# A transformer layer in one launch: last attention chunk reordered, last weight decision joined early, two junk matmuls gone

**Profile.** How to read it: one execution, slowest core, us unless ns; L and a number is a source line. 1 busy time by engine, 2 the same in 40 slices (tenths; PEclk the granted TensorE clock), 3 DMA queues, 4 the chain that set the end, 5 groups by cost and what they waited for, 6 DMA issues and landing times.

```text
span 180.9 us, 3800 instructions; the slowest of 8 cores (178.5 to 180.9 us)
## 1 busy us (share of the span) xinstructions
PE 170.7 (94%) x1474; PEld 115.5 (64%) x1474; DVE 135.5 (75%) x270; ACT 127.9 (71%) x213; POOL 56.1 (31%) x65
## 2 busy tenths in 40 slices
PE   7989899999999999999999999999999999999960
PEld 7964545765444454578685566948889889664630
DVE  2479677958995768986999678979799689980160
ACT  2988999798799677496889687676994698521000
POOL 2237042999102433781422531022113000000080
PEclk9999999999999999999999999999999999999996
DMA  5999916003364203470221180225000000000033
GB/s 92 276 294 313 353 76 232 0 4 105 127 232 136 100 0 101 147 279 4 62 62 58 53 355 4 79 101 232 4 0 4 0 0 4 4 4 0 4 120 121
DMA packets 5127, 18.70 MB, mean 103 GB/s; under 512 B 624, under 2 KB 880, under 8 KB 3952
## 3 DMA queue, kind: packets, MB, share of 16 engines
q1 hardware_dynamic: 4960, 18.35, 30.3%
q10 hardware_dynamic: 144, 0.02, 0.1%
HBM read 17.32 MB, written 1.05 MB: 102 GB/s over the span
## 4 chain that ended last, share of the span: by engine, by line
PE 68%; ACT 8%; DMA 6%; POOL 4%; DVE 4%; issue 4%; SPq 2%; DVEq 0%; ACTq 0%; POOLq 0%
PE main L441 14%; PE main L597 12%; PE main L501 10%; PE sc_ps L597 10%; PE main L756 8%; DMA raw<-w_v 6%; PE sc_ps L441 3%; PE sc_ps L756 3%; POOL kd_region L1417 2%; PE main L419 2%; DVE kvq_up L1128 2%; ACT att_h L790 2%; PE main L569 2%; SPq L333 1%; POOL tmp L1433 1%
## 5 line engine op out<-in xcount | busy, mean ns | idle before, releaser
L501 PE MATMUL main<-xto_region,kvq_up 128*128 128x512 f16 x84 | 18.4, 379 | 0.0
L597 PE MATMUL main<-pre_v,gate_region 128*128 128x256 f16 x96 | 14.4, 272 | 0.5 <-DVE h L1382 0.4
L756 PE MATMUL main<-stacks,att_h 128*128 128x512 f16 x66 | 14.7, 379 | 0.0
L1552 POOL TENSOR_TENSOR xa<-xa,u_sb 128x512 f32<-128x512 f32 x3 | 3.8, 1269 | 34.5 <-DVE u_sb L1409 34.4
L597 PE MATMUL main<-pre_v,kvq_up 128*128 128x256 f16 x96 | 14.4, 273 | 0.0
L1128 DVE SCALAR_TENSOR_TENSOR kvq_up<-raw,w_scale,kvq_up 128x2048 f16<-128x2048 f32 (+2 forms) x7 | 11.9, 1726 | 3.1 <-ACT kvq_up L790 3.1
L501 PEld LDWEIGHTS main<-xto_region,kvq_up 128*128 128x128 f16 x84 | 8.2, 100 | 9.4
L597 PE MATMUL sc_ps<-pre_v,kvq_up 128*128 128x256 f16 x80 | 12.0, 273 | 0.0
L597 PE MATMUL sc_ps<-pre_v,gate_region 128*128 128x256 f16 x80 | 12.0, 272 | 0.0
L1433 POOL TENSOR_TENSOR tmp<-kd_region,tmp 128x512 f16<-128x512 f32 x7 | 9.4, 1355 | 7.2 <-ACT tmp L790 5.2
L441 PE MATMUL main<-wu_region,xto_region 128*128 128x512 f16 x48 | 11.0, 380 | 0.1
(11 more groups left out here) (226 smaller groups left out, 435.1 us busy)
## 6 DMA issues: line engine op xcount, KB each, us to landing
raw<-w_gate SPq DMA_DIRECT2D x2, 1024.0 KB, 5.8
raw<-w_up SPq DMA_DIRECT2D x2, 1024.0 KB, 5.0
xa<-x_pre SPq DMA_DIRECT2D x2, 512.0 KB, 7.2
raw<-w_v SPq DMA_DIRECT2D x2, 512.0 KB, 10.5
xb<-x_own SPq DMA_DIRECT2D x1, 1024.0 KB, 13.6
raw<-w_q SPq DMA_DIRECT2D x1, 1024.0 KB, 15.7
raw<-w_u SPq DMA_DIRECT2D x1, 1024.0 KB, 7.6
raw<-w_o SPq DMA_DIRECT2D x1, 1024.0 KB, 4.9
```

Of the source, the lines that this page charges most:

```text
L501: last = nc.tensor.matmul(ps[:], weight(m, s, c)[:, g * P:(g + 1) * P], a[w][:, c, :], start=(c == 0 and n == 0), stop=(c == DC - 1 and n ...
L597: last = nc.tensor.matmul(ps[:, i * HALF:(i + 1) * HALF], weight(m, w, c)[:, cc * P:(cc + 1) * P], x2t[part][:, cc, tok], start=(part == 0 ...
L756: last = nc.tensor.matmul(ps[:, a:b], h_t[s][:, c, tile(t)], weight("down", w, c)[:, a:b], start=(c == 0 and n == 0), stop=(c == FC - 1 an ...
L1552: nc.gpsimd.tensor_tensor(x2[:, t, a:b], x2[:, t, a:b], u_sb[:, t, a:b], ALU.add).then_inc(pool_final, 1)
```

**Starting point.**

| What | Value |
|---|---|
| time, median of 3 runs | 186.01 us (183.52 to 186.41) |
| profiled execution, its own time | 182.76 us |
| its span on the slowest core | 180.9 us (cores: 178.5 to 180.9) |
| busy: TensorE (PE), VectorE (DVE), ScalarE (ACT), GpSimd (POOL) | 170.7, 135.5, 127.9, 56.1 us |
| mean granted TensorE clock, by core | 0.989 to 0.999 of full speed |
| chain of waits, early: "DMA raw<-w_v" | from 5.38 us, for 11.49 us |

**Reference program.**

```python
def attention(x):                        # x: (4, 1024, 512), 16 heads of 32, blocks of 64 tokens
    q, k, v, u = split(x @ W_qkvu.T, 4)
    q, k = silu(q), silu(k)              # per head from here
    for each block:                      # linear attention with a decay per head
        o = (q * q_decay) @ kv + ((q @ k.T) * diag_decay) @ v
        kv = block_decay * kv + (k * k_decay).T @ v
    o = u * (o * rsqrt(mean(o * o) + 1e-6))
    return o @ W_out.T

def ffn(x):                              # inner width 1408
    g, u = (x @ gate_w.T) * gate_s, (x @ up_w.T) * up_s
    return ((silu(g) * u) @ down_w.T) * down_s

x = x + attention(layernorm(x))
x = x + ffn(layernorm(x))
```

**Change tried.**

- At the start, the two junk matmuls ahead of w_k's norm (`WARM_NEXT`) go. The high part of the second transposed x tile is made by ScalarE (`x_high`) and no longer by VectorE, and w_k's last high part is made within `powers("k")`.
- In the chunk loop, ScalarE copies o of a chunk before u of the next. In the last chunk, TensorE makes the transposes of the second gated chunk inside `wo(0)`, `wo(1)` right behind it, and the last chunk's `from_chunk` and the third gated transposes between the two passes of u's last tile. VectorE and ScalarE follow in that order.
- The squares of gate2 and up2 and the norm that needs them come later: behind the x2 splits, and behind hidden step 2 instead of 0.
- Of the down product, piece 1 takes its last tile first and looks at its end. Piece 2 does its first block (block 8) with two terms before it waits for the last look. Only the third term, for all three blocks, is left inside a branch, and the other two blocks follow behind the join.

```diff
@@ -113,7 +113,7 @@
 GT_AT, WO_AT, RES_AT, X2_AT = 1, 3, 3, 6
 GT_SPLIT_AT = 0
 
-FFN_NORMS = {0: "gu2", 12: "down"}
+FFN_NORMS = {2: "gu2", 12: "down"}
 
 FFN_SQUARES = {0: ("down0",), 4: ("down2",), 8: ("down1",)}
 FFN_HIGHS = {5: ("gate2",), 7: ("up2",), 13: ("down0",), 15: ("down1",), 17: ("down2",)}
@@ -139,7 +139,7 @@
 H_RING, HIGH_LAG, LOW_LAG = 4, 2, 3
 
 
-WARM_FIRST, WARM_NEXT, WARM_LAST = 22, 2, 3
+WARM_FIRST, WARM_LAST = 22, 3
 
 
 def build_program(nc, x_own, x_pre, w_in, w_down_s, small_in, out):
@@ -617,14 +617,13 @@
                 te.wait_ge(freed["fl"], i + 1)
                 some = te.value_load(lossy[0:1, i:i + 1], min_val=0, max_val=1)
                 before = turn[0], dict(last_of), dict(uses)
-                first, second = (exact, general) if i < len(LOOKS) - 1 else (general, exact)
-                with te.If(some == 0 if first is exact else some != 0):
-                    first()
+                with te.If(some == 0):
+                    exact()
                 turn[0] = before[0]
                 last_of.clear(), last_of.update(before[1])
                 uses.update(before[2])
                 with te.Else():
-                    second()
+                    general()
 
             def keep_warm(n):
 
@@ -636,7 +635,6 @@
             te.wait_ge(cst_ready, 1)
             normed_transposes("xp", xa, 0, xn_ready, 1)
             normed_transposes("xp", xa, 1, xn_ready, 2)
-            keep_warm(WARM_NEXT)
             norms("k")
             keep_warm(WARM_LAST)
             two_tiles_of_k()
@@ -704,20 +702,22 @@
                     g_transposes(0)
                 if c == 3:
                     weights_ready(te, "o")
-                    wo(0)
-                    token_major("u", xto, NT - 1, "u")
-                    g_transposes(1)
+                    wo(0, lambda: g_transposes(1))
+                    wo(1)
 
                     te.wait_ge(freed["sc"], 2 * NT)
                     last_use = [last_of[(turn[0] + n) % NMAIN] for n in range(NMAIN)]
                     last_of.clear(), last_of.update(enumerate(last_use, HPG))
                     ring[:] = score + [ring[(turn[0] + n) % NMAIN] for n in range(NMAIN)]
                     turn[0] = 0
-                    from_chunk(c, ps, (0,))
-                    wo(1)
-                from_chunk(c, ps, (1,) if c == NT - 1 else (0, 1))
-                if c == NT - 1:
-                    g_transposes(2)
+
+                    def last_chunk_and_gates():
+                        from_chunk(NT - 1, ps)
+                        g_transposes(2)
+
+                    token_major("u", xto, NT - 1, "u", between=last_chunk_and_gates)
+                else:
+                    from_chunk(c, ps)
                 if c + 2 < NT:
                     new_state(c + 1)
             look(0)
@@ -742,24 +742,37 @@
                     if k == X2_AT:
                         x2_transposes(1)
 
-            def down(i, terms):
+            def down(i, terms, done=0, until=FC):
 
                 weights_ready(te, f"down{i}")
                 _, _, b0, blocks = PIECES[PIECE_NO[f"down{i}"]]
-                for n_out, (t, a, b) in enumerate(OUT_TILES):
+                order = list(enumerate(OUT_TILES))
+                if i == 1:
+                    order = order[NT - 1:] + order[:NT - 1]
+                for n_out, (t, a, b) in order:
                     te.wait_ge(h_lo, STEPS_DONE[i][t // 2])
                     if i == 0:
                         claim("dn")
                     ps = bank_of["dn", n_out]
-                    for c in range(b0, b0 + blocks):
+                    for c in range(b0 + done, min(b0 + blocks, until)):
                         for n, (s, w) in enumerate(terms):
                             last = nc.tensor.matmul(ps[:, a:b], h_t[s][:, c, tile(t)], weight("down", w, c)[:, a:b],
                                                     start=(c == 0 and n == 0), stop=(c == FC - 1 and n == len(terms) - 1),
                                                     skip_group_check=True)
                     if c == FC - 1:
                         last.then_inc(pe["dn"], 1)
-                    if t == 2 and i < 2:
+                    if (i, n_out) in ((0, 2), (1, len(OUT_TILES) - 1)):
                         look(4 + i)
+
+            def last_low_terms():
+
+                weights_ready(te, "down2")
+                _, _, b0, blocks = PIECES[PIECE_NO["down2"]]
+                for n_out, (t, a, b) in enumerate(OUT_TILES):
+                    te.wait_ge(h_lo, STEPS_DONE[2][t // 2])
+                    for c in range(b0, b0 + blocks):
+                        nc.tensor.matmul(bank_of["dn", n_out][:, a:b], h_t[0][:, c, tile(t)], weight("down", 1, c)[:, a:b],
+                                         start=False, stop=False, skip_group_check=True)
 
             def run(i, exact):
 
@@ -774,15 +787,21 @@
 
             def second_exact():
                 run(1, True)
-                for i in range(2, len(LOOKS)):
+                for i in range(2, len(LOOKS) - 1):
                     chosen(i)
 
             def second_general():
-                for i in range(1, len(LOOKS)):
+                for i in range(1, len(LOOKS) - 1):
                     run(i, False)
 
             chosen(0)
             either_way(1, second_exact, second_general)
+            down(2, SECOND_EXACT, 0, 9)
+            te.wait_ge(freed["fl"], len(LOOKS))
+            some = te.value_load(lossy[0:1, len(LOOKS) - 1:len(LOOKS)], min_val=0, max_val=1)
+            with te.If(some != 0):
+                last_low_terms()
+            down(2, SECOND_EXACT, 1)
 
 
         @block.scalar
@@ -870,12 +889,14 @@
                 act.wait_ge(pe["u"], c + 1)
                 copy(u_sb[:, c, :], bank_of["u", c][:]).then_inc(freed["u"], 1)
 
-            def o_out(c):
+            def o_out(c, between=None):
                 act.wait_ge(pe["o"], c + 1)
                 if c >= 2:
 
                     act.wait_ge(pe["gt"], c - 1)
                 copy(o_sb[:, c % 2, :], bank_of["o", c][:]).then_inc(freed["o"], 1)
+                if between:
+                    between()
 
                 act.wait_ge(freed["o"], c + 1)
                 if c >= 1:
@@ -900,6 +921,7 @@
             decay_heads(range(H - 4))
             square("k", ["k0", "k1", "k2"])
             x_high("xp", xtp, 0, x_hi, X_UP, bank_of["xp", 0])
+            x_high("xp", xtp, 1, x_hi, X_UP, bank_of["xp", 1])
             for piece in ("k0", "k1"):
                 high(piece)
             act.wait_ge(arg_ready, 1)
@@ -975,28 +997,25 @@
             for c in range(NT):
                 if c + 2 < NT:
                     p_high(c + 1, 0)
-                    u_out(c + 1)
                     p_high(c + 1, 1)
-                if c >= 2:
+                    o_out(c, lambda: u_out(c + 1))
+                if c == 0:
+                    square("gu1", ["up1"])
+                if c == 2:
 
                     act.wait_ge(pe["st"], NT - 1)
-                    x_high("gt", gt, c - 2, g_hi, 1.0, bank_of["gt", c - 2])
+                    x_high("gt", gt, 0, g_hi, 1.0, bank_of["gt", 0])
+                    o_out(c)
+                    high("gate1")
+                    x_high("gt", gt, 1, g_hi, 1.0, bank_of["gt", 1])
+                    p_high(c + 1, 0)
+                    p_high(c + 1, 1)
                 if c == NT - 1:
                     high("up1")
                     look("up0")
-
+                    x_high("gt", gt, 2, g_hi, 1.0, bank_of["gt", 2])
+                    o_out(c)
                     u_out(c)
-                    x_high("gt", gt, 2, g_hi, 1.0, bank_of["gt", 2])
-                if c >= 2:
-                    o_out(c)
-                if c == 2:
-                    high("gate1")
-                    p_high(c + 1, 0)
-                    p_high(c + 1, 1)
-                if c < 2:
-                    o_out(c)
-                if c == 0:
-                    square("gu1", ["up1"])
 
             act.wait_ge(pe["o"], NT)
             act.wait_ge(inter_done, NT)
@@ -1004,11 +1023,9 @@
 
             act.wait_ge(pe["sc"], NT)
             act.wait_ge(pe["vo"], NT)
-            square("gu2", ["gate2"])
             x_high("x2", x2t, 0, x2_hi, X_UP, bank_of["x2", 0])
             x_high("x2", x2t, 1, x2_hi, X_UP, bank_of["x2", 1])
-
-            square("gu2", ["up2"])
+            square("gu2", ["gate2"])
 
             def hidden_high(k):
                 half, c = STEPS[k]
@@ -1022,6 +1039,7 @@
                 nc.scalar.activation(silu_g[:, k % H_RING, :], bank_of["gu", k][:, 0:HALF], ACT.Silu,
                                      scale=sc_gate[:, c:c + 1]).then_inc(silu_done, 1)
                 if k == GT_SPLIT_AT:
+                    square("gu2", ["up2"])
                     x_high("gt", gt, 3, g_hi, 1.0, bank_of["gt", 3])
                 if k in ACT_LOOKS_AT:
                     look(ACT_LOOKS_AT[k])
@@ -1096,7 +1114,7 @@
 
                 ins.then_inc(pw_ready, 1)
 
```

(30 more changed lines are left out.)

**After the run.** Slower: a run takes 1.2% more time than it did.

The changed kernel takes 186.98 us (median of 42 runs) and the kernel before 185.79 us in the same comparison (42 runs). The ratio is 1.0119, with a 95% interval of 1.0092 to 1.0146: by it the change costs about 2.2 us. The profiled execution took 185.78 us, with a span of 183.9 us on the slowest core.

The account below looks back on a forecast made before the run. TensorE was taken to bound the kernel, busy 170.7 of 180.9 us. The terms 0 (start) - 0.9 (chunk loop) + 1.2 (tail), perhaps 0.2 us either way at the join, were called nearly nothing: 185.8 us, range 183.4 to 187.3.

Parts of the forecast that it names:

- the joined decision: At the joined decision ahead of the last down blocks: perhaps 0.2 us lost or won.
- every decision's join stalls TensorE's instruction stream: Whole kernel, 190 us: joins stall TensorE, moved gate 2 and up 2 squares delay hidden steps, 4 us; chance 0.03.
- Chunk loop: In the chunk loop, reordering can remove waits for o_sb, gated tiles' split and part before first gate matmul: 0.9 us less.
- Tail: After the last matmul: GpSimd's additions end 1.9 us behind TensorE instead of 0.7, so the program ends about 1.2 us later.
- Start: At the start: removing two junk matmuls only lengthens the wait for the third x tile's split; 0, at worst 0.3 us more.

**Why the prediction was right or wrong.**

The prediction was 185.8 us, nearly no change, with a range of 183.4 to 187.3 us and a chance of 0.93 for a time within 2%. The time was 186.98 us, within the range and within 2%, but slower by 1.2% (0.9% to 1.5%) where it had put no change. Its own terms, 0.9 us off in the chunk loop and 1.2 us on in the tail, add up to 0.3 us more, which on the 186.01 us then measured makes 186.3 us: 185.8 is below its own sum.

**The main cause, and the step that failed: the join ahead of the last down piece.** A join is the place behind a branch from which both sides go on with the same code. The changed kernel puts the last piece of the down product behind such a join, and so TensorE has to jump over the unused general side first. The prediction allowed for "perhaps 0.2 us lost or won at the joined decision". The profile of the changed kernel has a gap of 1.0 to 1.95 us (median 1.5) in the last down piece on all 8 cores, in which TensorE waits for no semaphore. With that piece alone moved back inside the exact side, the same matmuls in the same order, the gap was gone and the ratio to the kernel before fell from 1.0119 to 0.9982 (0.9946 to 1.0019). The mirror agrees: with the down part alone put into the kernel before, the gap was back on every core (1.7 to 2.3 us in all). In the eight profiles, all 32 cores on which the long jump comes ahead of the last down piece have a gap within that piece, and none of the 32 on which it comes behind.

The mechanism is the supply of instructions. Behind the join, TensorE's sequencer has to jump over the side not taken, and the general side of the later looks is long (four looks in the changed kernel, five in the kernel before): the jump took 3.3 to 3.9 us on all cores, wherever it stood. In the kernel before it stood behind the last matmul issued, where it was free. In the changed kernel the queued matmuls still covered it, but the sequencer soon had to wait once more. On the slowest core it went on at 170.3 us; a block of instructions was fetched from 171.3 us for 0.9 us, and the branch that should have followed at 170.9 us started at 173.6 us, when TensorE had been idle for 1.4 us. That this wait is for the fetched block is read from the order of the records; the 1.4 us between its arrival and the branch are not explained. A kernel without the load and the branch on the last look still had gaps of 0.4 to 1.1 us. So the jump makes the gap, and the load and the branch make it longer, probably because fewer instructions are issued ahead of them.

The Trainium skill, in "Runtime: NRT & Kernel Launch", section "Instruction fetch mechanics", states that "Branching breaks sequential prefetch": a taken branch to code outside the window at hand has to wait for a DMA fetch. The trace agrees with that for the jump itself, which took 3.79 us on the slowest core. The 2.7 us between the check of the loaded value and the branch right behind it came later, in code that follows the jump in order.

The prediction's own list of ways to the other side had "every decision's join stalls TensorE's instruction stream", with delayed hidden steps 4 us in all, as a remote case. Only this join stalled on every core. The other joins jump over the general side of one look and were there before; the one behind the hidden steps also stalled, by 0.62 us, on one of the changed kernel's 8 cores. The prediction looked at which matmuls the change moves and at what they wait for, and not at how far the program counter has to move between them.

**The gap may cost more than its length.** Moving the piece back gave 1.4% of 186 us, about 2.5 us, for a median gap of 1.5 us; but the intervals of the two ratios leave 1.4 to 3.7 us, and the medians of all runs give 1.7 us (186.98 and 185.28 us, on two occasions). A second cost was seen in other kernels: on two cores of eight with the junk matmuls back in the changed kernel, and on four of eight with the down part alone, the clock fell to 1.2 GHz behind the gap, and on one of them the last 12 wide matmuls took 4.42 us instead of 2.75. On these six cores the gap came to 2.15 to 2.6 us in all. The one profile of the changed kernel shows no such fall before the last matmul, so whether it adds to the loss there is not shown.

**Chunk loop: right, too small.** The prediction took 0.9 us off, for waits that the new order of the last chunk removes. From the first own-k matmul to the first gate matmul the stage went from 70.68 to 69.19 us, on every core alike: 1.49 us less. Of this, 0.99 us is idle time gone; the other 0.5 us is matmul time that the records show shorter, for which no cause was looked for. The sum put the hidden steps at nothing: they take 0.28 us more (44.99 to 45.27 us), 0.2 us of which is a new wait of the second decision's look for ScalarE, ahead of which the square of up 2 now stands.

**Tail: the right chain, a third of the size.** The prediction added 1.2 us. GpSimd's three additions end 2.1 us behind the last matmul instead of 0.7, 1.4 us later. But the end moved by only 0.4 us (5.7 to 6.1 us, medians of the 8 cores). On the slowest cores, the issue of the last store is over 3.4 us behind the last matmul instead of 2.1, and the end follows 2.7 us later instead of 4.0, so the late stores landed faster; why is not shown. The step that was mis-sized takes a later issue of the last store for an equally later end.

**Start: zero was right, for a reason that was half seen.** The prediction took the junk matmuls' removal as 0, as a later wait for ScalarE's split of the third x tile would take up what is saved ahead of it. With nothing but them removed from the kernel before, the ratio was 1.0008 (0.9962 to 1.0053). In the changed kernel that wait is 0.7 us on core 1 but gone on core 7, the slowest. What the prediction had not seen is the clock. With them gone, TensorE's clock fell to 1.2 GHz on more cores: in its profile on six of 8, between 11.5 and 13.7 us, where the profile before has none, and over its runs 48% of the cores had a mean clock at or under 0.985, against 21% before. The cores whose clock stays up have a median span of 179.0 us instead of 179.8, and those that fall take 183 to 184 us, as they did before in fewer cases. Whether the first is a gain isn't shown, as fewer cores make up that median. As the slowest of 8 cores counts, and 18 of the 20 runs before had such a core already, the time did not move beyond the interval. Whether the start adds some tenths of a us to the 2.2 us of the whole change stays open: the junk put back into the changed kernel gave 1.0073 (1.0028 to 1.0117), which overlaps 1.0119.

The stages of the two profiles, by their medians over the cores, give 1.5 us less (chunk loop), 0.3 more (hidden steps), 1.6 more (down product, with the gap) and 0.4 more (tail), which is 0.8 us more. That this lies close to the 0.3 us of the prediction's terms is partly luck: the chunk loop gave 0.6 us more and the tail cost 0.8 us less than it had put down, against 1.9 us for the down product and the hidden steps, of which it had put 0.2 us at most. The median spans of cores above the low clock point the same way: 179.8 us before (20 runs) and 180.4 us after (32 runs, on another occasion). What takes the slowest core from there to the 2.2 us of the ratio is not shown. The gap was longest on the slowest core of the profile (1.95 us), and 51% of the cores of the changed kernel had the low clock, but the removal of the junk alone, which brought nearly as many, moved the time by 0.1%.

**What to carry to other kernels.**

Joining two sides of a branch early to share code puts a jump over the unused side into the instruction stream. When that side is long, the jump took 3.3 to 3.9 us here, and the code behind it came late even though queued matmuls had covered the jump itself, so such a jump belongs behind the last matmul. A wait named "issue" in a stretch full of queued matmuls is the sign: look at the sequencer's branches and at the packets of the instruction queue beside it. When the time is that of the slowest of many cores, compare stages core by core and times over many runs, for one profile's slowest core is a draw: the share of cores at the low clock more than doubled here with hardly any change of the time.

**What was not expected of the hardware.**

- One taken jump over the general side of four or five looks occupied TensorE's sequencer for 3.3 to 3.9 us in every kernel, while the jumps at single looks mostly took 0.06 to 0.4 us. The one behind the hidden steps took 1.8 to 2.3 us on a few cores of three kernels, and left a gap of 0.6 to 1.2 us ahead of the down product. On the slowest core of the changed kernel the jump began at 166.3 us and was covered completely, by matmuls that ran on without a pause; so a queue worth nearly 4 us of wide matmuls was already issued.
- Instructions put in near the start change a stall 160 us later. With two junk matmuls back, the gap in the down product went from one of 1.0 to 1.95 us to two of 1.8 to 2.6 us together. The kernel with the down part alone, which has them too, also has two.
- A stall near the end can take the clock of what follows: in the windows of the kernel with the down part alone, 1.27 us of work in 3.6 us came ahead of a stretch at 1.2 GHz.
- Near the start the same holds: 3.68 us of work in 5.8 us came ahead of 6.8 us at 1.2 GHz, in which 8 wide matmuls followed each other every 0.43 us instead of every 0.22.
